# A graph layer on one core: duplicate search over four stages, value halves side by side, output projection by token tile

### What does this kernel compute?

```python
def reference(x, src, dst, edge_type_5, ...):
    xn = _layernorm(x)                                # x: 384 x 1024
    x = x + gnn(xn) + mix(xn)
    return x + ffn(_layernorm(x))

def gnn(x):                                           # 16 heads of 64
    q, k, v = x @ wq.T + bq, x @ wk.T + bk, x @ wv.T + bv
    q2, k2, v2 = heads(q @ wiq.T + biq), heads(k @ wik.T + bik), heads(v @ wiv.T + biv)
    mask[src, dst] = softplus(w)[edge_type - 1]       # 6144 edges, the last of equal edges counts; elsewhere -inf
    attn = softmax(einsum('hnd,hmd->hnm', q2, k2) / 8 + mask)
    return merge(attn @ v2) @ wo.T + bo

def mix(x):                                           # linear attention and a gated layer of width 341
    q, k, v = split(x @ Wqkv + bqkv)
    kv, k_sum = (elu(k) + 1).T @ v, sum(elu(k) + 1)
    x = layer_norm(x + ((elu(q) + 1) @ kv) / ((elu(q) + 1) @ k_sum + 1e-6), g1, b1)
    return layer_norm(x + (silu(x @ Wg + bg) * (x @ Wu + bu)) @ Wd + bd, g2, b2)

def ffn(t):                                           # 8 experts, the best one for each token
    p = softmax(t @ switch_w + switch_b)
    e = argmax(p)
    return p[e] * (gelu(t @ w1[e] + b1[e]) @ w2[e] + b2[e])
```

### What was edited?

- The duplicate search (16 pieces) goes with every second elu step, then with the value stage and the linear attention; each piece's indices are finished at once, and its scatter follows.
- The two 64-column parts (high and low) of a head's values lie side by side, so one 128-column stationary block holds both; the two halves of the output are added afterwards and split once for each pair of heads.
- The output projection's eight quarters use all eight slots. Its second half runs by token tile, and the last normalisation, the transposes and the logits of a tile come between the tiles.
- Work on constants comes ahead of the first sum; slot positions below 64 are worked out first, the rest later; counts come from four products, not nine.
- The products of the first expert's slot come between the steps of the gather.
- The experts' biases are loaded and split at another time and by other engines.

```diff
-WO_ORDER = ((0, 0), (0, 1), (0, 2), (1, 0), (0, 3), (1, 1), (1, 2), (1, 3))
+WO_ORDER = ((0, 0), (0, 1), (0, 2), (0, 3), (1, 0), (1, 1), (1, 2), (1, 3))
...
     if q < Q_WO:
         return 1 + (q - Q_PAIR) % 3
-    if q < Q_MOE:
-        return (q - Q_WO) % RING
-    return (q - Q_MOE + RING) % XRING
+    return (q - Q_WO) % XRING
...
-        vp = sb("vp", [P, 2, NT, P], F32R)
+        with nc.sbuf_tensor("codes", [P, 2, N], I32) as codes_t:
+            pass
+        vp = sb("vp", [P, NT, 2, P], F32R)
...
+                    if j % 2 == 0:
+                        first = sp.snap(i * (2 * N) + (2 + j // 2) * N)
+                        load_piece(first, j // 2, i * 2 + (j // 2 + 1))
...
+            for q in range(Q_WO, Q_WO + RING):
                 load(q * P, slot_of(q), q - RING + 1)
+            sp.wait_ge(w_started, Q_WO - 1)
+            for q in range(Q_WO + RING, Q_MOE):
+                sp.dma_start(raw_slot(slot_of(q)), w_stream[q * P:(q + 1) * P, :]).then_inc(raw_in[slot_of(q)], 16)
...
-            pool.wait_ge(edges_done, 1)
-            for g in range(PIECES):
-                for k in range(GROUP):
-                    c = g * GROUP + k
+            for n in range(PIECES):
+                if n + 2 < PIECES:
+                    codes_step(n % 2, n + 1)
+                pool.wait_ge(edges_done, n + 1)
+                if n:
+                    pool.wait_ge(scattered, 16 * GROUP * n)
+                for c in range(n * GROUP, (n + 1) * GROUP):
                     pool.indirect_dma_start(
                         out=table, out_offset=bass.IndirectOffsetOnAxis(ap=eidx[:, c:c + 1], axis=0),
                         in_=ef[:, 3, c:c + 1], in_offset=None).then_inc(scattered, 16)
-                pool.wait_ge(scattered, 16 * GROUP * (g + 1))
+            pool.wait_ge(scattered, 16 * EC)
...
-                nc.scalar.activation(vp[:, 0, :, :], ps[:, bank, 0:N].rearrange("p (t d) -> p t d", t=NT),
+                nc.scalar.activation(vps[:, :, 0, :], ps[:, bank, 0:N].rearrange("p (g d) -> p g d", d=DH),
                                      ACT.Copy).then_inc(acc_hi, 1)
...
+            def low_part(freed=None):
+
+                if freed is not None:
+                    act.wait_ge(acc_free, freed)
+                bank = acc.n % 2
+                act.wait_ge(acc_ready, acc.add())
+                nc.scalar.activation(low_rows[0:DH, :], ps[DH:P, bank, 0:N], ACT.Copy).then_inc(acc_hi, 1)
+
+            def out_part(p, freed):
+
+                act.wait_ge(acc_free, freed)
+                nc.scalar.activation(feat[0][:, 0, p, :], pair_out, ACT.Copy).then_inc(out_hi, 1)
...
                 acc_part(kp[:, 0, :], everyone, bias[:, bass.ds(p + B_IK, 1)])
                 prep(0 if last else 1)
-                acc_part(feat[0][head_rows(0), 0, bass.ds(p - 1, 1), :], head_rows(0), 0.0)
+                low_part()
                 pt_part(1)
                 acc.add()
                 prep(1 if last else 2)
-                acc_part(feat[0][head_rows(1), 0, bass.ds(p - 1, 1), :], head_rows(1), 0.0)
+                low_part(acc.value - 1)
                 values_hi()
+                out_part(bass.ds(p - 1, 1), acc.value - 1)
...
+            def piece(buf, c, into):
+
+                dve.wait_ge(codes_done, pieces.value + 1)
+                for k in range(GROUP):
+                    ins = nc.vector.scalar_tensor_tensor(
+                        out=into[k], in0=codes[buf][:, k * P:N], scalar=ef[:, 0, bass.ds(c + k, 1)],
+                        in1=maskb[:, k, k * P:N], op0=ALU.is_equal, op1=ALU.mult,
+                        accum_out=dup[:, bass.ds(c + k, 1)])
+                ins.then_inc(piece_done, 1)
+                dve.wait_ge(piece_done, pieces.add())
+                cs = bass.ds(c, GROUP)
+                then(nc.vector.scalar_tensor_tensor(out=ef[:, 1, cs], in0=dup[:, cs], scalar=0.0, in1=ef[:, 2, cs],
+                                                    op0=ALU.is_gt, op1=ALU.mult))
+                nc.vector.tensor_tensor(eidx[:, cs], ef[:, 1, cs], ef[:, 0, cs], ALU.add).then_inc(edges_done, 1)
+                edges.add()
...
-                buf = j % 2
-                dve.wait_ge(codes_done, pieces.value + 1)
-                for k in range(GROUP):
-                    ins = nc.vector.scalar_tensor_tensor(
-                        out=junk[k], in0=codes[buf][:, k * P:N], scalar=ef[:, 0, bass.ds(c + k, 1)],
-                        in1=maskb[:, k, k * P:N], op0=ALU.is_equal, op1=ALU.mult,
-                        accum_out=dup[:, bass.ds(c + k, 1)])
-                ins.then_inc(piece_done, 1)
-                dve.wait_ge(piece_done, pieces.add())
+                if j % 2 == 0:
+                    piece(j // 2, c, junk)
...
+                    if j % 2:
+                        n = 8 + 2 * h + j // 2
+                        piece(n % 2, n * GROUP, late_junk)
...
+                piece(mt % 2, (12 + mt) * GROUP, late_junk)
                 acc_part(pt[:, 1, mt, :], pt[:, 0, mt, :], everyone, 0.0)
+            piece(1, 15 * GROUP, late_junk)
...
+            def head_sum(s):
+
+                bank = acc.n % 2
+                acc.add()
+                dve.wait_ge(acc_hi, hi_no.add())
+                nc.vector.tensor_tensor(pair_out[s * DH:(s + 1) * DH, :], ps[0:DH, bank, 0:N],
+                                        low_rows[0:DH, :], ALU.add).then_inc(acc_free, 1)
+
+            def out_part(p):
+
+                dve.wait_ge(out_hi, out_no.add())
+                lo(feat[0][:, 1, p, :], pair_out, feat[0][:, 0, p, :]).then_inc(out_lo, 1)
...
+            dve.wait_ge(b12_lo, 1)
+            for _ in range(2):
+                prep_x()
+            for t in range(NT):
                 dve.wait_ge(mix_done, t + 1)
                 projected(0, t)
-            for _ in range(2):
-                prep_x()
             projected(1, 0)
+            prep_x()
+            normalised(0)
+            prep_x()
             projected(1, 1)
-            normalised(0)
+            split_x2(0)
+            normalised(1)
+            prep_x()
             projected(1, 2)
-            normalised(1)
-            dve.wait_ge(b12_lo, 1)
+            split_x2(1)
             normalised(2)
-            for _ in range(2):
-                prep_x()
-
-
-
-            hot3 = hot_r[:].bitcast(F32).rearrange("p (t e) -> p t e", t=NT)
+            prep_x()
...
+            near = rt[:, R_TOTAL, 2 * EXPERTS:2 * EXPERTS + NT]
+            nc.vector.tensor_scalar(rt[:, R_RANK, :], cnt, float(SLOT), float(8 * HALF), ALU.is_ge, ALU.mult)
+            then(nc.vector.tensor_tensor(rt[:, R_CAND, :], cnt, e64[:], ALU.add))
+            then(nc.vector.tensor_tensor(rt[:, R_RANK, :], rt[:, R_RANK, :], rt[:, R_CAND, :], ALU.add))
+            then(nc.vector.tensor_tensor(tile3(R_RANK), tile3(R_RANK), hot3, ALU.mult))
+            then(nc.vector.reduce_sum(near, tile3(R_RANK), AX_X))
+            for t in range(NT):
+                nc.vector.tensor_scalar(place[t], iota[:], near[:, t:t + 1], None,
+                                        ALU.is_equal).then_inc(place_done, 1)
...
-                    for n, (a, b) in enumerate(PASSES):
-                        ins = nc.tensor.matmul(ps[:, bank, 0:N], vp[:, a, mt, :], pt[:, b, mt, :],
-                                               start=(mt == 0 and n == 0), stop=(mt == NT - 1 and n == 2))
+                    for b in range(2):
+                        ins = nc.tensor.matmul(ps[:, bank, 0:N], vp[:, mt, s, :], pt[:, b, mt, :],
+                                               start=(mt == 0 and b == 0), stop=(mt == NT - 1 and b == 1))
...
-            def project(h, j):
-                token_major(slot_of(Q_WO + WO_ORDER.index((h, j))), j, feat[0], 5 - 3 * h, wo_ready)
-
-            pe.wait_ge(s_max, HEADS)
-            project(0, 0)
-            transpose_probs(0)
-            project(0, 1)
-            pe.wait_ge(acc_free, acc.value)
-            attend(0)
-            transpose_probs(1, 2)
-            project(0, 2)
-            attend(1)
-            project(1, 0)
-            pe.wait_ge(acc_free, acc.value)
-            for h, j in WO_ORDER[4:]:
-                project(h, j)
-
-
-            pe.wait_ge(wo_sum, 2 * NT)
-            for t in range(NT):
+            def project(h, t, j):
+
+                for kk in range(2):
+                    k = 2 * j + kk
+                    for n, (a, b) in enumerate(PASSES):
+                        ins = nc.tensor.matmul(ps[:, 2 + 3 * h + t, :], feat[0][:, b, k, t * P:(t + 1) * P],
+                                               split_of(slot_of(Q_WO + h * RING + j), a)[:, kk * HALF:(kk + 1) * HALF],
+                                               start=(k == 0 and n == 0), stop=(k == KT - 1 and n == 2))
+                        if kk == 0 and n == 0:
+                            first = ins
+                if j == 3:
+                    ins.then_inc(wo_ready, 1)
+                return first
+
+            def project_all(j):
```

(159 more changed lines are left out.)

205 lines of the change are left out of this document (93 added, 112 removed).

### What did one profiled run look like?

One profiled execution on the slowest core, in us unless ns is written; L12 is line 12 of the kernel. 1 busy time (PEld: TensorE's weight loads), 2 busy tenths in 40 slices (PEclk: granted clock), 3 DMA queues, 4 the chain that ended last, 5 costly groups with the idle time before them and its releaser, 6 DMA issues.

```text
span 663.6 us, 9424 instructions
## 1 busy us (share of the span) xinstructions
PE 581.2 (88%) x3143; PEld 530.8 (80%) x3143; DVE 457.2 (69%) x751; ACT 317.2 (48%) x467; POOL 218.7 (33%) x184
## 2 busy tenths in 40 slices
PE   3899889999999999999998889999799569888860
PEld 2888788888999999998887889999688557676650
DVE  6799997525444554644797878677747947999962
ACT  3455444310333333432745645665435614999950
POOL 5665442555553990600089450000012100000001
PEclk9899999999999999999999999999999759999985
DMA  8476765400346334563222432221254303899925
GB/s 296 137 210 202 185 179 191 133 26 1 103 127 225 121 127 158 161 205 96 63 96 67 137 112 95 63 93 65 96 169 154 111 17 127 313 413 411 411 86 206
DMA packets 32961, 102.68 MB, mean 155 GB/s; under 512 B 5376, under 2 KB 9536, under 8 KB 32928
## 3 DMA queue, kind: packets, MB, share of 16 engines
q1 hardware_dynamic: 27792, 90.02, 40.1%
q0 software_dynamic: 4992, 11.72, 5.7%
q10 hardware_dynamic: 144, 0.52, 0.3%
HBM read 96.65 MB, written 5.60 MB: 154 GB/s over the span
## 4 chain that ended last, share of the span: by engine, by line
PE 57%; DVE 17%; DMA 10%; issue 6%; POOL 4%; ACT 3%; SPq 1%; POOLq 0%; DVEq 0%; ACTq 0%
PE ps L1421 31%; PE ps L1435 8%; DVE wsp L894 5%; DMA rowbuf<-in_dst_rows 5%; DVE big L894 3%; PE ps L1554 3%; DMA raw_x<-in_w_experts 3%; PE ps L1544 2%; PE ps L1649 2%; PE ps L1529 2%; PE ps L1491 2%; PE ps L1472 2%; POOL work L476 2%; PE ps L1564 1%; POOL row_buf L474 1%
## 5 line engine op out<-in xcount | busy, mean ns | idle before, releaser
L1421 PE MATMUL ps<-big,wsp 128*128 128x384 f32 x1680 | 306.4, 340 | 15.9 <-DVE wsp L894 10.9
L1421 PEld LDWEIGHTS ps<-big,wsp 128*128 128x128 f32 x1680 | 294.4, 190 | 24.2 <-DVE wsp L894 9.1
L894 DVE TENSOR_TENSOR wsp<-raw,wsp 128x1024 fp32r<-128x1024 f32 x121 | 164.9, 1377 | 32.2 <-ACT wsp L595 29.8
L595 ACT ACTIVATE wsp<-raw 128x1024 fp32r<-128x1024 f32 x89 | 93.5, 1053 | 41.1 <-PE ps L1435 19.5
L1435 PE MATMUL ps<-wsp,big 128*128 128x512 f32 x288 | 66.7, 391 | 4.0 <-DVE snm L1100 3.5
L494 POOL DMA_INDIRECT edge_table<-ef,eidx x48 | 51.2, 1066 | 50.9 <-DMA edge_table<-ef,eidx 32.4
L1435 PEld LDWEIGHTS ps<-wsp,big 128*128 128x128 f32 x288 | 53.7, 188 | 15.6 <-DVE snm L1100 3.8
L602 ACT ACTIVATE big<-ps,bias 128x384 f32 x24 | 14.0, 583 | 82.5 <-PE ps L1421 82.5
L905 DVE SCALAR_TENSOR_TENSOR big<-ps,bias,big 128x384 f32 x24 | 14.8, 618 | 51.0 <-ACT big L602 50.9
L564 POOL DMA_DIRECT2D slot_y<-maskb x8 | 4.5, 563 | 117.6 <-DVE maskb L1338 117.6
L894 DVE TENSOR_TENSOR big<-raw_x,big 128x1024 fp32r<-128x1024 f32 x32 | 37.8, 1216 | 4.8 <-ACT big L772 4.7
(11 more groups left out here) (230 smaller groups left out, 844.1 us busy)
## 6 DMA issues: line engine op xcount, KB each, us to landing
raw<-in_w_stream SPq DMA_DIRECT2D x89, 512.0 KB
raw_x<-in_w_experts SPq DMA_DIRECT2D x32, 512.0 KB, 6.7
raw<-in_w_experts SPq DMA_DIRECT2D x32, 512.0 KB
rowbuf<-in_src_rows SPq DMA_DIRECT2D x16, 192.0 KB, 4.1
rowbuf<-in_dst_rows SPq DMA_DIRECT2D x16, 192.0 KB, 5.0
rowbuf<-in_rowb POOLq DMA_DIRECT2D x6, 512.0 KB, 6.1
slot_y<-maskb POOLq DMA_DIRECT2D x8, 256.0 KB, 5.5
tok<-in_x SPq DMA_DIRECT2D x3, 512.0 KB, 4.0
```

What stands on the lines that cost most here:

```text
L595: nc.scalar.activation(wsp[:, 0, slot, :], raw[:, slot, :], ACT.Copy).then_inc(w_hi, 1)
L894: return nc.vector.tensor_tensor(dst, value, hi.bitcast(F32), ALU.subtract)
L1421: ins = nc.tensor.matmul(ps[:, bank, 0:N], wsp[:, a, slot, k * P:(k + 1) * P], moving[:, b, k, :], start=(k == 0 and n == 0), stop=(k == K ...
```

### What were the times without the change?

| | before |
|---|---|
| median of 3 runs | 667.09 us |
| profiled execution, its time | 665.32 us |
| its span | 663.6 us |
| TensorE busy | 581.2 us (88%) |
| VectorE busy | 457.2 us (69%) |
| ScalarE busy | 317.2 us (48%) |
| GpSimd busy | 218.7 us (33%) |
| granted TensorE clock, mean | 0.961 |

### What was expected?

Bounds differ by stage: VectorE in elu, TensorE in the pairs, waits around the output projection, saturated DMA in the experts. Savings of 6 + 7 + 12 (projection 9, routing 3) + 1 = 26 us give 641 us, range 631 to 654.

### Faster or slower?

Run time went down by 2.5%.

The changed kernel takes 649.71 us, the median of four runs (647.44 to 651.89), against 667.61 us for the kernel before beside it (663.29 to 669.68, four runs). The ratio is 0.9749, with a 95% interval of 0.9714 to 0.9784: 17.9 us or 2.5% faster. Both profiled executions lie some 2 us under their kernel's median, so their spans may be compared.

What follows compares the result with a forecast made beforehand.

Steps and rivals of the forecast that it cites:

- Search out of the elu stage: Elu stage: half of the sixteen search pieces leave VectorE, so TensorE's own time becomes the bound; 6 us off.
- Value halves: Pairs of heads: six matmuls instead of nine for a head's values, 0.52 us less for each of 16 heads; 7 us counted.
- Projection by tile: Output projection: two tiles' sums, transposes and logits hide under remaining matmuls, only the last tile's chain stays bare; 9 us.
- Routing: Routing after the logits: a shorter chain, estimated from the chain's length; 3 us off.
- First slot amid the gather: Gather and first expert: the first slot's products amid the gather gain perhaps 1 us.
- Experts keep their length: Experts: DMA is saturated (1.03, 413 GB/s), so their stage keeps its length and only starts earlier.

### Why was the prediction right, and where its terms were not?

The prediction was 641 us, with a range of 631 to 654 and a chance of 0.93 for faster by over 1%. The kernel went from 667.61 to 649.71 us, 17.9 us less, inside the range and in its upper half. The direction was right, and so was what binds the elu stage, the late pairs and the experts, but of the 26 us forecast a third didn't come. Of its five terms the one for the duplicate search (6 us) came out within what the runs can tell, those for the routing (3 us) and the first slot (1 us) held, and those for the value halves (7 us) and the projection by tile (9 us) were too large, the second by a factor of four. Nothing made up for them; the range, which reached 13 us above the forecast, was wide enough to hold both misses.

**The main causes of the measured gain.** It has two large parts. The duplicate search no longer stands whole in the elu stage, where VectorE was busy 69.3 of 71.8 us: with the search put back there alone the kernel took 655.5 us, 5.8 us more. And the tail, that is the output projection by tile, the shorter routing and the first slot amid the gather: with these three as before, and the two other parts kept, it took 657.8 us, 8.1 us more by the medians and 6.6 us between the traces' marks. As ratios to the kernel before, run beside each of them, the two are 5.2 and 5.0 us, with some 5 us of uncertainty each; but every run of both lay above every run of the changed kernel. The value halves add 3.8 us in the pairs' trace, which the times don't resolve: with them undone the kernel took 651.1 us.

**Search out of the elu stage, 6 us expected: right in the mechanism, and 4 to 6 us in size.** The prediction took VectorE for the bound of this stage, and with half of the search gone VectorE is busy 57.3 of 68 us and binds it no longer. The value stage starts at 93.6 us instead of 99.8 in the two profiled executions, but at 93.6 to 95.4 us in six traces of kernels with this search, so the marks give 4.3 to 6.2 us. The pieces fell on stages where VectorE had room: the stage of v takes TensorE 33 us before and after.

**Value halves, 7 us expected: mis-sized.** The step read that nearly all of the removed matmul time comes back, 0.52 us for each of 16 heads. A head's product did fall from 1.56 to 1.04 us, but the seven steps between the pairs' scores became only 3.4 us shorter (153.4 to 150.0 us), and what follows the last scores 0.9 us: 4.3 us of the 7. Two things are in between. First, the prediction read one stretch of late pairs, in which TensorE is busy 59.2 of 59.5 us, and took it for all pairs. In three of the steps before it GpSimd normalises and adds whole rows, and VectorE's scaling of the probabilities, on which TensorE waits, stretches meanwhile: 4.17 us in place of 1.08 at its worst. These three steps take 70.9 us after and 69.7 us before, so the saved matmuls brought nothing there: TensorE is busy 2.2 us less in them and idle 3.4 us more. With GpSimd's row work left out the seven steps took 137.7 us, and 143.3 us with the values as before: there the halves are worth 5.7 us, and with GpSimd's work in place 3.8 us (2.9 to 4.5 us by the scatter of four traces). Second, even with TensorE as the bound a pair gains 0.9 us against the old layout of the values, not 1.04. Where TensorE is the bound, the added sum and split cost nothing that shows: without GpSimd's rows it is busy 19.30 of a pair's 19.35 us with them in it. Whether they cost something in the three steps in which it waits for VectorE is not parted by a run.

**Projection by tile, 9 us expected: mis-sized, about 2.3 us measured.** This is the step that failed most. From the last scores to the end of the logits the tail takes 60.4 us, and 62.7 us with projection, routing and gather as before. The prediction had the mechanism: what stands bare behind the projection did shrink, from 20.0 to 10.2 us against that kernel. But it put too little against it for what moved inside. The projection grew from 37.3 us (469.50 to 506.84) to 46.6 us. Of that 4 us are the transposes and logits themselves (1.06, 1.09 and 1.85 us), which the prediction had named; 3.8 us are waits for a tile's normalised rows, whose chain runs over VectorE's sum and statistics, GpSimd's power and VectorE again; and 1.6 us are the first 18 products, which took 5.99 us instead of 4.39, at a mean granted clock of 0.72 from 464.32 to 470.31 us. So 9.8 us less behind the projection stand against 9.2 us more in it, and the rest of the 2.3 us is an earlier start: the projection begins 3.7 us after the last scores' start, not 5.3 us, because it waits for one head's maxima less. With the order by tile kept, but the transposes and logits put behind the whole projection, the body was 7.8 us shorter (38.8 us) and the part behind it 9.8 us longer: 2.0 us by the marks, not 7 to 9, and nothing that the times resolve (651.1 us). Nor did both tiles go inside: only the first tile's logits do, the second's follow the last product.

**Routing, 3 us expected: right,** 2.9 us, read from the first product that counts tokens to the first of the gather. **First slot amid the gather, 1 us expected: about right,** 1.5 us from the gather's first product to the bias product of the first expert, and 1.1 us against the trace of the kernel before.

**Experts keep their length: right.** They stay at a DMA share of 1.03 and 410 GB/s, and from the gather's start to the end it is 120.8 us before and 119.3 us after, so the earlier start reached the end in full.

The sum of the terms measured by marks is 6.2 (search) + 3.4 and 0.9 (value halves, in the pairs and in the tail) + 2.3 (projection) + 2.9 (routing) + 1.5 (first slot) = 17.2 us. The remaining 0.8 us of the 18.0 us of span lie between the value stage and the first scores, where one execution differs from another by more than that.

How far two executions differ there can be read from four kernels that are the same up to the pairs but for the values' layout: they started their first scores at 310.7 (the changed one), 313.1, 314.9 and 315.2 us. Against the changed kernel's trace the last of them is 1.6 us later at the value stage; one group of 18 products in the linear attention takes 5.96 us instead of 4.37, with a granted clock of 0.83 from 140 to 150 us where the changed kernel's trace has 1.00, 1.6 us more; and TensorE waits 1.7 us instead of 0.6 for split weights behind it. So the changed kernel's trace is the most favourable of the four, and gains of 1 to 2 us that are read from single marks ahead of the pairs are not settled.

### What carries over to other kernels?

Read a saving per iteration in every iteration it is to act in, not in the steadiest stretch: here three of seven steps between the pairs were held by another engine's row work, and 1.8 of the 5.7 us that the saved matmuls were worth without it were lost in them. When work is moved under a long run of matmuls, add to its own time the waits of its chain of small steps, since TensorE took its work in order here and stopped for each: of the 9.8 us that the bare tail lost, 7.8 us came back as a longer body. An engine that is busy 97% of a stage can bind it even where TensorE is busy 88% of it: shifting eight pieces of 1.23 us gave 4 to 6 us at once. And a mark read from one trace a side carries the scatter of both: the value stage started up to 1.8 us apart in six traces of kernels with the same search.

### What did the runs show that was not expected?

- GpSimd's clearing of a 128 x 1536 buffer (1.48 us), which the change moved to directly behind the row additions, seems to hold VectorE like an addition does: three scalings ended 0.5 us after the clearing in this trace and in two others, as at another place three (366.35 to 370.17 us) ended 0.5 us after an addition (369.62). In the kernel before, without the clearing there, the same three took 3.19 us instead of 4.17. No run took the clearing away alone, so this is not shown.
- GpSimd's rows cost the pairs 12.3 us in all, more than the value halves, the routing and the projection by tile gained together (3.8 + 2.9 + 2.3 us). 3.4 of these 12.3 us are not waiting: TensorE is busy 138.7 us in the seven steps with the rows and 135.3 without, most of it in two steps with a granted clock of 0.93 instead of 1.00 (20.75 us instead of 19.30 in the first of them). The rows are part of the result, so this is what moving them elsewhere could win at most.
- Small products behind the projection stand bare and are slower too: at a mean granted clock of 0.59 (508.29 to 529.98 us, with transposes and logits behind the projection) a tile's logits took 3.42 to 3.58 us, and 1.85 us between the projection's products. The first transposes, right behind the projection, took 1.04 us; the next ones, after TensorE had waited 4.04 us, took 1.97 us at a granted clock of 0.50, that is 1.2 GHz instead of 2.4.
- The first 18 products of the projection took 5.99 to 6.01 us after a wait of 1.8 us in all four traces with six matmuls for a head's values ahead of them, and 4.38 and 4.39 us in the two with nine. It is the clock, 0.72 against 1.00 in the stretch of these products, here in the changed kernel and then in the one with nine:

```profile
464.32:470.31 5.99, 5.99 (x20) 4.73 (x21) 5.42 (x17) 5.58 (x14) 0.00 (x0) 0.72 0.00 1
```

```profile
470.61:474.83 4.22, 4.22 (x19) 3.44 (x20) 3.27 (x13) 4.22 (x13) 0.00 (x0) 1.00 0.00 0
```

  The kernel with nine needs 65.0 us from the last scores to the gather, the changed one 65.6 us: the lower clock costs 1.6 us there, more than the 1.0 us of the two heads' matmuls saved in the tail. With the old projection, which waits 3.46 us at this place, the same products took 4.39 us behind six matmuls, so the number of matmuls alone doesn't decide it; what does is not shown.
